# Next group's product with B ahead of a gate and up block's products; GpSimd halves one norm's sums of late chunks; projection split and step size first

**Profiler page.** One profiled execution on the slowest core, in us unless ns is written; L12 is line 12 of the kernel. 1 busy time (PEld: TensorE's weight loads), 2 busy tenths in 40 slices (PEclk: granted clock), 3 DMA queues, 4 the chain that ended last, 5 costly groups with the idle time before them and its releaser, 6 DMA issues.

```text
span 2240.8 us, 32650 instructions
## 1 busy us (share of the span) xinstructions
PE 2014.2 (90%) x11454; PEld 1832.2 (82%) x11454; DVE 1436.8 (64%) x2117; ACT 1044.2 (47%) x2337; POOL 1565.8 (70%) x972
## 2 busy tenths in 40 slices
PE   6588748878789889899999999999999999999999
PEld 4243327778688889799999899899899999999999
DVE  5667777678766778776778676778677774211111
ACT  3877765566454555454555454555444332210000
POOL 4789779999977877977877876877879895110100
PEclk8798779989889999999999999999999999999999
DMA  8899857788767678586667486667587877787786
GB/s 330 334 386 401 319 212 285 261 284 291 268 245 287 217 251 277 184 313 215 221 233 270 172 313 218 222 232 270 174 295 255 282 250 262 253 291 269 253 296 214
DMA packets 120051, 594.13 MB, mean 265 GB/s; under 512 B 10448, under 2 KB 22992, under 8 KB 80208
## 3 DMA queue, kind: packets, MB, share of 16 engines
q1 hardware_dynamic: 119888, 592.04, 74.0%
HBM read 506.97 MB, written 85.03 MB: 264 GB/s over the span
## 4 chain that ended last, share of the span: by engine, by line
PE 60%; DVE 15%; ACT 7%; issue 7%; POOL 7%; DMA 4%; SPq 1%; DVEq 0%; ACTq 0%; POOLq 0%
PE FP L873 50%; DVE ring L1323 6%; PE FP L754 4%; POOL ring L1464 3%; DVE ring L1198 3%; POOL y L1421 2%; ACT SC L955 2%; DVE FP L1294 1%; PE FP L898 1%; DMA w_scratch<-wts 1%; PE FP L788 1%; DMA wts<-w_scratch 1%; PE FP L831 1%; PE FP L724 1%; DMA y<-mod_w 1%
## 5 line engine op out<-in xcount | busy, mean ns | idle before, releaser
L873 PE MATMUL FP<-xhi,wts 128*128 128x368 f32 (+2 forms) x4224 | 1051.3, 325 | 70.6 <-issue 21.9
L873 PEld LDWEIGHTS FP<-xhi,wts 128*128 128x128 f32 x4224 | 754.4, 193 | 79.2 <-issue 71.7
L1464 POOL TENSOR_TENSOR ring<-ring,c_row 128x736 f32<-128x736 f32 (+2 forms) x336 | 575.4, 1713 | 238.2 <-ACT hst L974 237.7
L873 PE MATMUL FP<-xlo,wts 128*128 128x368 f32 (+2 forms) x2112 | 683.2, 323 | 0.0
L955 ACT ACTIVATE SC<-dtb,aneg 128x368 f32<-128x368 f32 (+2 forms) x768 | 409.4, 538 | 556.5 <-DVE ring L1323 556.2
L873 PE MATMUL FP<-hhi,wts 128*128 128x368 f32 (+5 forms) x2376 | 577.4, 324 | 23.6 <-POOL hlo L1480 15.2
L1323 DVE TENSOR_TENSOR_SCAN ring<-SC,hst,ring 128x368 f32<-128x368 f32 (+1 forms) x640 | 580.0, 948 | 4.2 <-ACT SC L955 3.8
L1421 POOL TENSOR_TENSOR y<-y,ring 128x736 f32<-128x736 f32 (+1 forms) x320 | 554.8, 1734 | 13.8
L873 PEld LDWEIGHTS FP<-hhi,wts 128*128 128x128 f32 (+1 forms) x2376 | 412.3, 188 | 30.9 <-issue 21.3
L873 PEld LDWEIGHTS FP<-xlo,wts 128*128 128x128 f32 x2112 | 407.9, 193 | 1.1
L873 PE MATMUL FP<-hlo,wts 128*128 128x368 f32 (+5 forms) x1188 | 382.6, 322 | 0.0
(11 more groups left out here) (137 smaller groups left out, 1995.3 us busy)
## 6 DMA issues: line engine op xcount, KB each, us to landing
wts<-w_scratch SPq DMA_DIRECT2D x243, 1152.0 KB, 5.2
wts<-w_scratch SPq DMA_DIRECT2D x91, 896.0 KB, 4.9
wts<-w_scratch SPq DMA_DIRECT2D x51, 1024.0 KB, 5.7
w_scratch<-wts SPq DMA_DIRECT2D x43, 1152.0 KB, 8.8
modw<-mod_w SPq DMA_DIRECT2D x20, 1024.0 KB, 12.2
raw<-w_gu SPq DMA_DIRECT2D x29, 576.0 KB, 9.0
w_scratch<-wts SPq DMA_DIRECT2D x16, 896.0 KB, 10.1
w_scratch<-wts SPq DMA_DIRECT2D x9, 1024.0 KB, 6.1
```

The costliest lines, as they stand in the source:

```text
L873: last = mm(out, w, x, start=(start and k == 0 and e == 0), stop=(stop and k == n - 1 and e == 2))
L1464: G.tensor_tensor(buf, buf, over_pair(c_of(k)), ALU.mult).then_inc(g_hc, 1)
```

**Timings so far.**

| what | us |
|---|---|
| time, median of 3 runs | 2237.89 (2236.88 to 2247.33) |
| the profiled execution's own time | 2242.7 |
| its span | 2240.8 |
| TensorE busy in the span | 2014.2 (90%) |
| VectorE busy | 1436.8 (64%) |
| ScalarE busy | 1044.2 (47%) |
| GpSimd busy | 1565.8 (70%) |
| TensorE idle from 600 us on, mostly in 71 us of listed waits | 73 |

**Computes.**

```python
mod = (_silu(L0_c) @ L0_wmod).reshape(L0_c.shape[0], 6, 1, -1)
sa, ca, ga, sb, cb, gb = (mod[:, 0], mod[:, 1], mod[:, 2], mod[:, 3], mod[:, 4], mod[:, 5])
...
h = _layernorm(x, axis=-1) * (1 + ca) + sa
x = x + ga * _L0_attn_ref(h, ...)
h = _layernorm(x, axis=-1) * (1 + cb) + sb
x = x + gb * _L0_ffn_ref(h, ...)

# in _L0_attn_ref
xp = jnp.einsum('bld,rd->blr', x, x_proj_w)
dt_in = xp[..., :DT_RANK]
B = xp[..., DT_RANK:DT_RANK + D_STATE]
C = xp[..., DT_RANK + D_STATE:]
dt = jax.nn.softplus(jnp.einsum('blr,dr->bld', dt_in, dt_proj_w) + dt_proj_b)
dA = jnp.exp(dt[..., None] * A)
dBx = dt[..., None] * B[:, :, None, :] * x[..., None]
def step(h, inp):
    dA_t, dBx_t, C_t = inp
    h = dA_t * h + dBx_t
    y = jnp.einsum('bdn,bn->bd', h, C_t)
    return (h, y)

# in _L0_ffn_ref
gate = _matmul_lora(x, gate_w, gate_a, gate_b)
up = _matmul_lora(x, up_w, up_a, up_b)
hidden = jax.nn.silu(gate) * up
out = _matmul_lora(hidden, down_w, down_a, down_b)
```

**Change tried.** Three things change. For the first norm of chunks 3, 4 and 5 GpSimd adds tiles 0 to 3 of x and tiles 4 to 7 (two instructions, pairs of tiles, into `hb`), and the same for the squares (in place in `dtb`); TensorE then sums four tiles in place of eight, the sum in one piece after group 16 in place of two pieces after 17 and 18, the squares in one piece after 22 in place of 21 and 22. On VectorE, where a gate and an up block's products stood ahead of all pieces of a unit, the pieces ahead of the unit's first group and then that group's `dbx` go before them. In the first stretch the projection of chunk 0 and its split (`proj`, `xs`) stand ahead of modulation row 10, and both step sizes' ScalarE parts (`sp`) ahead of the copies of rows 10 and 11.

```diff
@@ -176,12 +176,23 @@
               5: [("norm", 0), ("norm", 1), ("aff", 0), ("norm", 2), ("norm", 3), ("aff", 1)], 6: [("aff", 2), ("aff", 3)]}
 
 
+FOLD_FROM = 3
+HEAD_FOLDED = {n: [x for x in at if x[0] not in ("sum", "sum2", "cen", "sq", "sq2")] for n, at in HEAD_AT.items()}
+for n, pieces in {13: [("fold", 0)], 14: [("fold", 1)], 16: [("sum", 0)], 18: [("cen", 0), ("cen", 1)], 19: [("cen", 2), ("cen", 3)],
+                  20: [("fold", 2), ("fold", 3)], 22: [("sq", 0)]}.items():
+    HEAD_FOLDED[n] = pieces + HEAD_FOLDED.get(n, [])
+
+
+def folded(k, c):
+    return k == 0 and c >= FOLD_FROM
+
+
 WHOLE = ("sum", "sum2", "sq", "sq2", "rstd")
 
 
 def head(c, n):
     out = []
-    for kind, i in HEAD_AT.get(n, []):
+    for kind, i in (HEAD_FOLDED if c >= FOLD_FROM else HEAD_AT).get(n, []):
         if kind in WHOLE:
             out.append((kind, 0, c))
         elif kind in ("cen", "norm", "aff"):
@@ -274,8 +285,8 @@
     out += [("vrow", 3), ("vcopy", 3), ("grow", 4)] + cols(0, 1, 2, 3) + [("vrow", 5), ("rstd", 0, 0), ("late", 0), ("vcopy", 5), ("consts",)]
     out += [("norm", 0, 0, q) for q in range(PAIRS)] + row(6) + [("rowc", 6)] + cols(4, 5) + [("late", 1), ("aff", 0, 0, 0), ("aff", 0, 0, 1)]
     out += row(7) + [("rowc", 7)] + cols(6) + [("late", 2), ("aff", 0, 0, 2)] + cols(7) + [("late", 3), ("aff", 0, 0, 3), ("dtw",)]
-    out += [("vrow", 8), ("vcopy", 8), ("grow", 9), ("vrow", 10), ("proj", 0), ("xs", 0), ("vcopy", 10), ("lx", 1), ("dt", 0, 0), ("dt", 0, 1)]
-    out += row(11) + [("sp", 0, 0), ("rowc", 11), ("sp", 0, 1)] + cols(8, 9, 10, 11) + [("soft", 0, 0), ("keep", 0, 0), ("soft", 0, 1), ("keep", 0, 1)]
+    out += [("vrow", 8), ("vcopy", 8), ("grow", 9), ("proj", 0), ("xs", 0), ("vrow", 10), ("lx", 1), ("dt", 0, 0), ("dt", 0, 1)]
+    out += row(11) + [("sp", 0, 0), ("sp", 0, 1), ("vcopy", 10), ("rowc", 11)] + cols(8, 9, 10, 11) + [("soft", 0, 0), ("keep", 0, 0), ("soft", 0, 1), ("keep", 0, 1)]
     out += [("late", 4), ("mod", 1), ("ini", 0, 0), ("u", 0, 0), ("u", 0, 1)] + prep() + [("first",)] + prep()
     a = MOD_EACH
     at = {}
@@ -465,6 +476,7 @@
         v_used, v_hlo, v_half = sem("unit_used"), sem("lora_lo_ready"), sem("gate_half_used")
 
         g_prep, g_lo, g_hc, g_add, g_ini = sem("prep_lo_ready"), sem("pass_lo_ready"), sem("state_c_ready"), sem("y_added"), sem("y_started")
+        g_fold = sem("halves_added")
         g_h2, g_hlo = sem("h2_lo_ready"), sem("hidden_lo_ready")
 
         N_CONST = 4 * 16
@@ -749,9 +761,9 @@
                         last = mm(out, mrow[0:1, BY_TENSOR.index(b) % ROW_SLOTS, i * P:(i + 1) * P], ones[0:1, 0:1], start=True, stop=True)
                 last.then_inc(pe_col, 1)
 
-            def tile_sum(bank, of, T, tiles):
+            def tile_sum(bank, of, T, tiles, count=ND):
                 for i in tiles:
-                    last = mm(bank, ones[:, :], of[:, i, 0:T], start=(i == 0), stop=(i == ND - 1))
+                    last = mm(bank, ones[:, :], of[:, i, 0:T], start=(i == 0), stop=(i == count - 1))
                 return last
 
             def sum_split(k, c):
@@ -805,6 +817,10 @@
                     else:
                         y_summed(pe, c)
                     bank_free(pe, *p)
+                    if folded(k, c):
+                        pe.wait_ge(g_fold, 4 * (c - FOLD_FROM) + 2)
+                        tile_sum(bank_of(*p), hb[:, c % 2, :, :], CH[c], range(ND // 2), ND // 2).then_inc(pe_sum, 1)
+                        return
                     tile_sum(bank_of(*p), y[:, c % 3, :, :], CH[c], range(sum_split(k, c)))
                 elif kind == "sum2":
                     _, k, c = p
@@ -813,6 +829,11 @@
                     tile_sum(bank_of("sum", k, c), y[:, c % 3, :, :], CH[c], range(sum_split(k, c), ND)).then_inc(pe_sum, 1)
                 elif kind == "sq":
                     _, k, c = p
+                    if folded(k, c):
+                        pe.wait_ge(g_fold, 4 * (c - FOLD_FROM) + 4)
+                        bank_free(pe, *p)
+                        tile_sum(bank_of(*p), dtb[:, c % 2, :, :], CH[c], range(ND // 2), ND // 2).then_inc(pe_sq, 1)
+                        return
                     pe.wait_ge(a_sq, PAIRS * ln_index(k, c) + PAIRS // 2)
                     bank_free(pe, *p)
                     tile_sum(bank_of(*p), dtb[:, c % 2, :, :], CH[c], range(ND // 2))
@@ -1226,7 +1247,7 @@
                     V.scalar_tensor_tensor(out=mod[:, GB, :], **signed(mod[:, GB, :])).then_inc(v_mod, 1)
                 dve.wait_ge(v_mod, n)
 
-            def piece(p):
+            def piece(p, between=()):
                 kind = p[0]
                 if kind == "mod":
                     mod_vectors(p[1])
@@ -1311,6 +1332,8 @@
                     g = group_id(c, n)
                     if group_after(c, n):
                         dbx(*group_after(c, n))
+                    for unit in between:
+                        used(*unit)
                     dve.wait_ge(v_dbx, g + 1)
                     if c and q == 0:
                         dve.wait_ge(a_save, 3 * NS + s + 1 if c == 1 else group_id(c - 1, n) + PAIRS)
@@ -1395,12 +1418,17 @@
                 for u in range(NU):
                     g = c * NU + u
                     last = UNITS[(g - 1) % NU][0]
-                    if last == "up":
-                        used(*divmod(g - 2, NU))
+                    pieces = list(PIECES[c][u])
+                    ends = [divmod(g - 2, NU)] if last == "up" else []
                     if g and last != "gate" and u not in LATE_PIECES:
-                        used(*divmod(g - 1, NU))
-                    for p in PIECES[c][u]:
-                        piece(p)
+                        ends.append(divmod(g - 1, NU))
+                    first = next((k for k, p in enumerate(pieces) if p[0] == "grp"), None)
+                    if first is None or last != "up":
+                        for unit in ends:
+                            used(*unit)
+                        ends, first = [], None
+                    for k, p in enumerate(pieces):
+                        piece(p, ends if k == first else ())
                     if u in LATE_PIECES:
                         used(*divmod(g - 1, NU))
                     if u == LATE_PIECES[0]:
@@ -1445,6 +1473,16 @@
                     s, w = i % PREP_SLOTS, lo_cols(PREP[i])
                     pool.wait_ge(a_prep, i + 1)
                     G.tensor_tensor(wts[:, s, 1, 0:w], prep_raw(i)[:, 0:w], wts[:, s, 0, 0:w].bitcast(F32), ALU.subtract).then_inc(g_prep, 1)
+                elif kind == "fold":
+                    _, c, part = p
+                    q, T = part % 2, CH[c]
+                    if part < 2:
+                        pool.wait_ge(d_x[c % 3], 16 * (c // 3 + 1))
+                        pool.wait_ge(g_h2, PAIRS * (c - 1))
+                        G.tensor_tensor(pair_of(hb, c, q), ypair(c, q), ypair(c, q + 2), ALU.add).then_inc(g_fold, 1)
+                    else:
+                        pool.wait_ge(a_sq, PAIRS * (ln_index(0, c) + 1))
+                        G.tensor_tensor(pair_of(dtb, c, q), pair_of(dtb, c, q), pair_of(dtb, c, q + 2), ALU.add).then_inc(g_fold, 1)
                 elif kind == "ini":
                     _, c, q = p
                     pool.wait_ge(a_ini, PAIRS * c + q + 1)
```

**Forecast.** The prediction took TensorE to set the time in the passes. Its sum: 14 us saved, less 3 for waits and 3 at the scan's end, plus 1 and 1, gives 10 us off: 2228 us, range 2214 to 2240.

**Outcome.** Faster: a run takes 1.6% less time than it did.

The change took the kernel from 2238.36 us (median, 2236.88 to 2247.33) to 2203.95 us (2202.29 to 2205.80): 34.4 us less, a ratio of 0.9843 with a 95% interval of 0.9825 to 0.9860. Its profiled execution has a span of 2200.5 us, 40.3 us under the span before.

The account below looks back on a forecast made before the run.

Parts of the forecast that it names:

- TensorE sets the time in the passes: In the passes TensorE is the limit, busy 306 of 325 us and 316 of 330 us in two of them.
- VectorE's new order was put at 1 us: The product with B fits VectorE's 4 us idle for the up block; scan 0.9 us earlier, counted as 1 us.
- GpSimd's halves were to save 14 us of matmuls at a price of 3 us of waits: Chunks 3, 4 and 5: four tiles fewer in each sum save 4.7 us a chunk; 3 us allowed for waits.
- the tight place: The squares' fold waits for all four squares, then takes 3.6 us; TensorE comes to the sum some 2 us after.
- The way to a slower kernel that was named: GpSimd late with its halves, TensorE standing 8 us in each of three chunks: 2248 us; slower by over 0.5%: 0.13.
- A faster TensorE was to meet the end of the scan sooner and lose 3 us there: Waits for the low half of the second norm's output, 6.5 us in two passes, may take back some 3 us.
- The first stretch's new order was put at 1 us: The projection's earlier place may give 2 us; DMA and preparation work may hide half, so 1 us is counted.

**Why it came out faster than predicted.**

The prediction was 2228 us, in a range of 2214 to 2240; the kernel took 2203.95 us, 34 us less than before in place of 10. The direction was right; the size was not, nor were the prices of the halves and of VectorE's order.

The main cause of the 34 us is that TensorE waits less in the passes, by two separate routes, neither of which takes work from it. With VectorE's new order alone (the product of the next group's input with B ahead of a gate and up block's products) the kernel took 2219.1 us in place of 2240.1. With the norm's sums only moved to their new places, which shifts other pieces and PSUM banks too, and no halves, it took 2223.2 us. The first stretch's new order alone gave 3.2 us (2236.9). GpSimd's halves, meant as the saving, cost 6.7 us: the whole change without them took 2197.3 us. By the medians -21.1 - 16.9 - 3.2 + 6.7 = -34.5 us, and -34.4 was measured. So the parts add up, more closely than could be counted on: the interval of the first alone reaches from 13 to 28 us. In the profile of the whole change without halves, passes 1 to 3 are 34.2 us shorter than before: 25.3 us of it is idle time of TensorE that is gone, and 8.9 us is busy time for the same matmuls. With the halves they are 27.0 us shorter, with 7.2 us less idle time.

**TensorE sets the time in the passes.** Right. What the sum left out is that 56 us of passes 1 to 3 were its idle time, of which new orders alone could take 25 us, and that a wait can cost more than its own length. Before the change it waited 2.01 us for the normed tiles at 1065.69 us of pass 2, and in the stretch right behind that it ran at 1.2 GHz for most of the time, with a granted clock of 0.55 (length, busy times, granted clock third from the end):

```profile
1058.00:1063.00 5.00, 5.00 (x31) 5.00 (x31) 3.74 (x6) 2.43 (x6) 5.00 (x4) 1.00 0.56 169
1063.00:1066.00 3.00, 0.99 (x7) 0.72 (x6) 2.90 (x5) 1.28 (x3) 2.36 (x3) 1.00 0.50 149
1066.00:1069.50 3.50, 3.50 (x14) 3.50 (x13) 3.50 (x5) 1.84 (x5) 2.11 (x2) 0.55 0.54 216
1069.50:1075.00 5.50, 5.50 (x33) 4.92 (x32) 3.48 (x6) 5.50 (x13) 4.68 (x4) 0.98 0.32 102
```

In 3.5 us it began 14 matmuls where at the full clock before it began 31 in 5 us, so some 8 were missing, 1.3 us at that rate. Not every wait has this price: behind one of the same length, also for the normed tiles, that ended at 1402.8 us of pass 3, the clock stayed full:

```profile
1402.80:1406.30 3.50, 3.50 (x21) 3.50 (x22) 3.50 (x5) 1.57 (x4) 2.11 (x2) 1.00 0.57 229
```

With VectorE's new order alone the same matmuls of passes 1 to 3 took 6.4 us less busy time (938.5 to 932.1), besides 11.1 us less idle time, while the granted clock of each of these passes rose by 0.01: over a third of the 17.5 us is clock. The Trainium skill, "TensorE: Matmul & The Clock Gate", section "HAM oscillation — how this bites in real kernels", tells of a kernel whose matmuls start each time at half rate because the array waited for a transfer before them. Here the traces agree, in the four-tile sum of 4.82 us behind a wait of 7.25 us.

**VectorE's new order was put at 1 us, because TensorE hardly waits for VectorE.** This is the step that failed worst; it was worth some 20 us. Read by the engine named, TensorE's waits for a VectorE result were indeed short, some 10 us in passes 1 to 3. But a wait for GpSimd's low half of a hidden block, or for ScalarE's copy of a step size, ends when that engine gets there in its list of work, and all the lists follow the scan on VectorE. With the order alone the wait for the hidden block fell from 9.3 to 4.2 us in passes 1 to 3, that for the step size's copy from 4.5 to 1.5 us and that for the normed tiles from 7.1 to 4.5 us. VectorE had stood 81.4 us for ScalarE's tanh of the gate block in these passes and now stood 37.5 us, as the product with B is done in that time; other waits took part of this back, and its idle time as a whole fell by 21.5 us. That each of TensorE's waits shortened because the scan ran earlier is argued from this order of work; no run separates them.

**The places and the banks were not in the sum.** The list of pieces decides which unit a piece stands before, and it feeds the plan that gives each product its PSUM bank. Moving the sums by a group or two changed the bank of 181 of 542 items. With that alone the kernel took 2223.2 us in place of 2240.1, and the waits for the normed tiles fell from 7.1 to 2.7 us in passes 1 to 3, and those for ScalarE's copy of a step size from 4.5 us to nothing. The second had its cause in the bank plan, where a step size no longer takes the bank of the one before it. The first had not, as the bank waited for and the unit that the norm stands before are the same in both plans; that VectorE reached the norm sooner is likely and not shown. How much of the 17 us belongs to banks and how much to places stays open; they were not run apart.

**GpSimd's halves were to save 14 us of matmuls at a price of 3 us of waits.** The size of the work was right at the full clock: four float32 tiles take 2.3 to 2.6 us. The waits were not: 14.5 us for the halves of x, and in pass 1 the four-tile sum behind its wait took 4.82 us, hardly less than the 5.11 us of all eight tiles without one. The squares were named as the tight place, by the distance from their last input to their use; TensorE never waited for them. No wait of its own was counted for the sum of x. But x is fresh from memory, and its load is issued near the start of the pass: in pass 1, which begins at 651.3 us, at 655.25 us. GpSimd was ready for it at 657.8 us and had it at 662.9. GpSimd stood 10.8 us for that load in the three passes, and TensorE asked for the sum one or two groups earlier than before. With x summed by TensorE alone and only the squares halved, the kernel took 2193.1 us, 10.9 us less than with both halves. Whether halves of x at a later place, behind the load, would pay was not run. The way to a slower kernel that was named (GpSimd late with its halves, 8 us in each of three chunks) did happen, at 14.5 us in place of 24 and in the sum of x alone, and was outweighed.

**A faster TensorE was to meet the end of the scan sooner and lose 3 us there.** It did not: the wait for the low half of the second norm was 9.1 us in passes 1 to 3 before and 9.5 us after.

**The first stretch's new order was put at 1 us.** Alone it gave 3.2 us (0.9969 to 0.9996): the first scan came 4.9 us sooner after the modulated tiles, and less of that was lost behind it than the half that was assumed.

**What to carry to other kernels.**

When one engine is near full, ask of each of its waits which in-order queue ends it and what else stands in that queue; a short wait's label names the last link, not the one that can be moved, and a slow clock behind the wait, where the trace shows one, belongs to its price. Work that is moved to another engine inherits the inputs' arrival: look up when the load is issued before an addition is put ahead of the old consumer. And when a list feeds a planner of places or buffers, run the new plan without the new work once, to tell which of the two gave the gain.

**What the runs showed of the hardware.**

A wait of TensorE of 2.0 us was followed by a stretch of 3.5 us with a granted clock of 0.55, mostly 1.2 GHz; another of the same length was followed by 3.5 us at the full 2.4 GHz. A sum of four float32 tiles of 368 columns took 2.63 us at 2.4 GHz and 4.82 us after a wait of 7.25 us. A load of x of eight tiles of 368 columns, issued while weights were loading too (DMA share 0.78, 257 GB/s from 655.0 to 662.6 us), was in use 7.65 us after its issue.
